# The row maxima of an attention block: negated and split after the transposition instead of before it

### What is the reference?

```python
qp = layernorm(x) @ Wq.T
k, v = split(ctx_512 @ Wkv_expand.T, 2)
scores = where(causal, einsum('bhqd,bhkd->bhqk', qh, kh) / sqrt(32), lowest)
o = einsum('bhqk,bhkd->bhqd', softmax(scores), vh)
x = x + tanh(g_xattn[0]) * (o @ Wout.T)
# quant_dequant: one step per row, max|v| / 127
gate, up = split(quant_dequant(layernorm(x)) @ quant_dequant(w_gate_up).T, 2)
x = x + tanh(g_ffn[0]) * (quant_dequant(silu(gate) * up) @ quant_dequant(w_down).T)
```

### What does the change do?

The maxima are transposed as they are, in float32, 16 columns per block of rows instead of 32. ScalarE's copy out of PSUM multiplies by -1 and rounds to the high part; VectorE then makes the low part from the same PSUM bank and that high part. The two transfers into `heads` each wait for their own part. `negate` on VectorE, with its two operations, is gone. All queues are put into another order; the steady slot's part of that is shown in its core, the opening and the ending are left out.

```diff
-        nm = keep("nm", [P, ST, 2, NHEAD], F32R)
-        nmT = keep("nmT", [2 * NHEAD, S], F32R)
+        nmT = keep("nmT", [NHEAD, 2, S], F32R)
...
 # ScalarE
-                        act.activation(nmT[:], psum[0:2 * NHEAD, 0, 0:S], ACT.Copy).then_inc(s["mt_copied"], 1)
+                        act.activation(nmT[:, 0, :], psum[0:NHEAD, 0, 0:S], ACT.Copy, scale=-1.0).then_inc(s["mt_copied"], 1)
-                def move_rows(X):
-                        act.wait_ge(s["mt_copied"], X + 1)
+                def move_rows(X, part):
+                        act.wait_ge(s["mt_split" if part else "mt_copied"], X + 1)
...
 # VectorE
-                def negate(X):
-                        dve.wait_ge(s["max_done"], 2 * NHEAD * (X + 1))
-                        wait_for(dve, s["mt_done"], X)
-                        dve.tensor_scalar(nm[:, :, 0, :], mx[:, X % 2, :, :], -1.0, None, ALU.mult).then_inc(s["nm_hi"], 1)
-                        dve.wait_ge(s["nm_hi"], X + 1)
-                        dve.scalar_tensor_tensor(out=nm[:, :, 1, :], in0=mx[:, X % 2, :, :], scalar=-1.0,
-                                                 in1=nm[:, :, 0, :].bitcast(F32), op0=ALU.mult,
-                                                 op1=ALU.subtract).then_inc(s["nm_lo"], 1)
+                def split_rows(X):
+                        dve.wait_ge(s["mt_copied"], X + 1)
+                        wait_for(dve, s["m_moved"], 2 * DMA * X)
+                        dve.scalar_tensor_tensor(out=nmT[:, 1, :], in0=psum[0:NHEAD, 0, 0:S], scalar=-1.0,
+                                                 in1=nmT[:, 0, :].bitcast(F32), op0=ALU.mult,
+                                                 op1=ALU.subtract).then_inc(s["mt_split"], 1)
...
 # TensorE, maxima_rows
-                        pe.wait_ge(s["nm_lo"], X + 1)
+                        pe.wait_ge(s["max_done"], 2 * NHEAD * (X + 1))
-                            last = pe.transpose(psum[0:2 * NHEAD, 0, t * P:(t + 1) * P],
-                                                nm[:, t, :, :].rearrange("p a h -> p (a h)").bitcast(F32), ident[:])
+                            last = pe.transpose(psum[0:NHEAD, 0, t * P:(t + 1) * P], mx[:, X % 2, t, :], ident[:])
...
 # GpSimd, slot(b)
                     select(b, 5)
+                    add_blocks(b, 5)
+                    low_t(b + 3, 0)
                     select(b, 6)
+                    add_blocks(b, 6)
+                    select(b, 7)
+                    add_blocks(b, 7)
                     low_t(b + 3, 1)
-                    select(b, 7)
-                    add_blocks(b, 5)
-                    add_blocks(b, 6)
-                    add_blocks(b, 7)
...
 # ScalarE, slot(b)
                     copy_t(b + 3, 1)
+                    exps(b, 7)
                     copy_u(b, 0)
-                    exps(b, 7)
...
 # VectorE, slot(b)
-                    negate(b + 1)
+                    split_rows(b + 1)
                     residual(b - 1, 0)
+                    weigh_rows(b + 2)
+                    residual(b - 1, 1)
                     measure(b - 1, 0)
-                    residual(b - 1, 1)
-                    measure(b - 1, 1)
-                    weigh_rows(b + 2)
+                    reciprocals(b)
+                    split_reciprocals(b)
...
-                    reciprocals(b)
-                    split_reciprocals(b)
+                    measure(b - 1, 1)
...
 # TensorE, slot(b)
                     scores(b + 1, 12)
+                    score_pair(b, 6)
                     scores(b + 1, 13)
                     transposed(b + 3, 1)
-                    score_pair(b, 6)
                     output(b - 1, 0, 1)
                     scores(b + 1, 14)
+                    score_pair(b, 7)
                     scores(b + 1, 15)
-                    score_pair(b, 7)
```

More of the change, by code:

```diff
@@ L413, in opening @@
                     spread_q_lo(1, 0)
-                    spread_q_hi(1, 1)
+                    load_weights(1)
                     spread_k_hi(1, 0)
                     spread_k_lo(1, 0)
+                    spread_k_lo(1, 1)
                     spread_q_lo(1, 1)
+                    spread_k_hi(1, 1)
+                    spread_q_hi(1, 1)
                     load_rows(3)
-                    spread_k_lo(1, 1)
+                    spread_q_hi(1, 2)
+                    spread_q_lo(1, 2)
@@ L430, in opening @@
                     load_weights(2)
+                    spread_q_lo(2, 0)
                     spread_q_hi(2, 0)
                     spread_q_hi(2, 1)
+                    spread_k_lo(2, 0)
                     move_weights(1)
-                    spread_q_lo(2, 0)
+                    load_rows(4)
+                    spread_q_hi(2, 2)
+                    spread_k_hi(2, 0)
+                    spread_q_hi(2, 3)
+                    spread_k_hi(2, 1)
+                    spread_k_lo(2, 1)
                     spread_q_lo(2, 1)
-                    spread_q_hi(2, 2)
@@ L451, in slot @@
+                    spread_k_hi(b + 1, 3)
+                    move_weights(b + 1)
                     store_x1(b - 2)
-                    spread_k_hi(b + 1, 3)
-                    spread_k_lo(b + 1, 3)
+                    spread_q_hi(b + 2, 0)
+                    spread_q_hi(b + 2, 1)
+                    load_residual(b - 1)
+                    spread_k_hi(b + 2, 0)
                     load_context(b + 3)
-                    load_residual(b - 1)
-                    move_weights(b + 1)
+                    spread_q_lo(b + 2, 0)
@@ L501, in ending @@
                     turn(1)
+                    load_x(5)
+                    load_x(6)
+                    load_x1(1)
                     turn(2)
+                    store_xq(B - 3)
                     store_xq(B - 2)
-                    store_x1(B - 1)
[L505 to L509, removed]
+                    load_x(7)
+                    turn(3)
+                    load_x1(2)
+                    store_out(0)
+                    store_out(1)
+                    turn(4)
+                    store_x1(B - 1)
                     store_xq(B - 1)
@@ L938, in copy_rows @@
                         wait_for(act, s["m_moved"], 2 * DMA * X)
-                        act.activation(nmT[:], psum[0:2 * NHEAD, 0, 0:S], ACT.Copy).then_inc(s["mt_copied"], 1)
-                def move_rows(X):
+                        act.activation(nmT[:, 0, :], psum[0:NHEAD, 0, 0:S], ACT.Copy, scale=-1.0).then_inc(s["mt_copied"], 1)
+                def move_rows(X, part):
                     if present(X):
-                        act.wait_ge(s["mt_copied"], X + 1)
+                        act.wait_ge(s["mt_split" if part else "mt_copied"], X + 1)
                         wait_for(act, s["st_done"], PAIRS * (X - 1))
-                        for part in range(2):
-                            act.dma_start(qs[3 * HD + part:3 * HD + part + 1, X % 2, :, :].bitcast(F32),
-                                          nmT[NHEAD * part:NHEAD * (part + 1), :].bitcast(F32)).then_inc(s["m_moved"], DMA)
+                        act.dma_start(qs[3 * HD + part:3 * HD + part + 1, X % 2, :, :].bitcast(F32),
+                                      nmT[:, part, :].bitcast(F32)).then_inc(s["m_moved"], DMA)
                 def copy_steps():
@@ L1019, in opening @@
                     copy_t(3, 0)
+                    copy_u(0, 0)
                     exps(0, 6)
                     high_t(3, 1)
+                    exps(0, 7)
                     copy_t(3, 1)
-                    exps(0, 7)
-                    copy_u(0, 0)
                     copy_rows(1)
-                    move_rows(1)
+                    move_rows(1, 0)
+                    move_rows(1, 1)
+                    weights(2)
                     copy_v(2, 0)
-                    weights(2)
                     copy_u(0, 1)
                 def slot(b):
-                    norm2(b - 2, 0)
                     exps(b, 0)
                     copy_v(b + 1, 1)
-                    norm2(b - 2, 1)
-                    high_q(b + 2, 0)
-                    exps(b, 1)
-                    high_o(b - 1, 0)
-                    norm1(b + 3, 0)
-                    exps(b, 2)
-                    high_q(b + 2, 1)
-                    exps(b, 3)
-                    norm1(b + 3, 1)
-                    high_o(b - 1, 1)
+                    exps(b, 1)
+                    norm2(b - 2, 0)
+                    high_o(b - 1, 0)
+                    high_q(b + 2, 0)
+                    high_q(b + 2, 1)
+                    exps(b, 2)
+                    norm1(b + 3, 0)
+                    norm1(b + 3, 1)
+                    exps(b, 3)
+                    norm2(b - 2, 1)
                     high_k(b + 2, 0)
                     copy_k(b + 2, 0)
+                    high_k(b + 2, 1)
                     exps(b, 4)
-                    high_k(b + 2, 1)
+                    high_o(b - 1, 1)
                     copy_k(b + 2, 1)
@@ L1121, in ending @@
                     silu(4, 2)
```

(102 more changed lines are left out.)

313 lines of the change are left out of this document (139 added, 174 removed).

### What did one profiled run look like?

The page is one execution under the profiler, slowest core; times in us unless marked ns, Lnnn a source line. Parts: engine busy times, 40 slices in busy tenths (PEclk is TensorE's granted clock), DMA queues, the critical chain, the costliest instruction groups (busy, mean ns, idle before and its releaser), DMA issues. The chain is left out here.

```text
span 736.4 us, 17040 instructions
## 1 busy us (share of the span) xinstructions
PE 707.3 (96%) x5401; PEld 510.6 (69%) x5401; DVE 628.7 (85%) x1900; ACT 411.9 (56%) x626; POOL 568.1 (77%) x763
## 2 busy tenths in 40 slices
PE   3989999999999999999999999999999999999996
PEld 3877878878879879888888887665444444444442
DVE  5677888888988889888889887869999999999994
ACT  5457666657667667667576664264444343443431
POOL 6448667787787887787787867388798988888884
PEclk9999999999999999999999999999999999999999
DMA  9897966867877877678678859982556675665757
GB/s 251 200 227 195 257 155 216 242 159 213 230 199 202 214 210 225 181 216 236 153 232 231 210 143 212 252 179 78 116 141 140 147 163 129 151 136 142 159 121 207
DMA packets 137983, 137.59 MB, mean 187 GB/s; under 512 B 90381, under 2 KB 99879, under 8 KB 137767
## 3 DMA queue, kind: packets, MB, share of 16 engines
q1 hardware_dynamic: 136832, 135.97, 71.9%
q10 hardware_dynamic: 1063, 0.54, 0.4%
HBM read 40.24 MB, written 25.31 MB: 89 GB/s over the span
## 5 line engine op out<-in xcount | busy, mean ns | idle before, releaser
L1222 DVE CUSTOM_DVE_ANT_0 junk<-psum,mask 128x128 f32<-128x128 f32 (+1 forms) x512 | 153.0, 353 | 52.8 <-PE psum L1621 51.0
L2075 PE MATMUL psum<-w1q,xqb 128*128 128x512 bf16 (+1 forms) x768 | 158.8, 362 | 0.6 <-DMA xqb<-xq_scratch 0.4
L924 ACT ACTIVATE prob<-psum 128x768 f32<-128x768 f32 x128 | 103.8, 811 | 77.8 <-PE psum L1714 76.8
L798 POOL TENSOR_TENSOR hidden<-hidden 128x512 f32<-128x512 f32 (+1 forms) x94 | 110.6, 1195 | 25.7 <-ACT hidden L1134 24.2
L2075 PEld LDWEIGHTS psum<-w1q,xqb 128*128 128x128 bf16 x768 | 73.8, 98 | 80.5 <-issue 3.0
L615 POOL TENSOR_SCALAR_AFFINE_SELECT prob<-prob 128x512 f32<-128x512 f32 x128 | 83.9, 661 | 48.6 <-ACT prob L924 47.7
L1139 ACT ACTIVATE hidden<-hidden,round_bias,hinv 128x1408 f32<-128x1408 f32 x31 | 48.4, 1562 | 113.5 <-DVE hinv L1539 113.5
L623 POOL TENSOR_TENSOR prob<-prob 128x256 f32<-128x256 f32 x128 | 92.3, 736 | 2.0
L2085 PE MATMUL psum<-w2q,hqT 128*128 128x512 bf16 x341 | 78.5, 379 | 0.0
L1668 PE MATMUL psum<-xT_hi,wq_hi 128*128 128x256 f32 x256 | 74.7, 292 | 1.2 <-POOL xT_lo L630 1.2
L1621 PE MATMUL psum<-heads 96*128 96x256 f32 x256 | 73.7, 334 | 0.0
(11 more groups left out here) (131 smaller groups left out, 1812.2 us busy)
## 6 DMA issues: line engine op xcount, KB each, us to landing
heads<-k_hi SPq DMA_DIRECT2D x128, 128.0 KB, 3.9
heads<-q_hi SPq DMA_DIRECT2D x128, 128.0 KB, 3.5
xln<-x_dram SPq DMA_DIRECT2D x16, 512.0 KB, 4.1
heads<-k_lo SPq DMA_DIRECT2D x64, 128.0 KB, 4.0
heads<-q_lo SPq DMA_DIRECT2D x64, 128.0 KB, 3.8
x<-x_dram SPq DMA_DIRECT2D x16, 512.0 KB, 3.9
x_scratch<-x SPq DMA_DIRECT2D x16, 512.0 KB, 4.8
x1b<-x_scratch SPq DMA_DIRECT2D x32, 256.0 KB, 3.3
```

What stands on the lines that cost most here:

```text
L798: pool.tensor_tensor(up[t % 3][:, o], gate[t % 3][:, o], up[t % 3][:, o], ALU.mult).then_inc(f["prod_done"], 1)
L924: act.activation(prob[:, g % 2, pair % 2, 0:CAUSAL // P].rearrange("p k h q -> p h k q"), psum[:, 2:4, 0:CAUSAL].rearrange("p h (k q) -> p ...
L1222: dve.tensor_tensor_reduce(junk[:, n % 2, 0:w], psum[:, h % 2, cols], m, 1.0, LOWEST, ALU.add, ALU.max, mx[:, X % 2, t, h:h + 1]).then_inc ...
L2075: last = pe.matmul(psum[:, bank, 0:w], xqb[:, t % 4, k, :], w1q[:, k, half * I + o:half * I + o + w], start=(k == 0), stop=(k == KH - 1))
```

### What were the times without the change?

| what | value |
| --- | --- |
| median of 3 runs | 739.61 us (739.6 to 741.44) |
| the profiled execution's own time | 738.22 us |
| its span in the trace | 736.4 us |
| TensorE (PE) busy | 707.3 us, 96% |
| weight loads (PEld) busy | 510.6 us, 69% |
| VectorE (DVE) busy | 628.7 us, 85% |
| ScalarE (ACT) busy | 411.9 us, 56% |
| GpSimd (POOL) busy | 568.1 us, 77% |
| first and last copy of the transposed maxima | at 47.7 and 470.7 us |

### What happened to the run time?

Run time went up by 0.54%.

The kernel became slower: 743.97 us in the median of 20 runs (739.42 to 747.8), against 739.75 us of the kernel before in as many runs of the same comparison. The ratio is 1.0054, with a 95% interval of 1.0034 to 1.0074. The profiled execution took 744.78 us, its span is 743.0 us.

A forecast was written before the change was run, and what follows sets the result against it. TensorE was taken to set the attention part's time, busy 83.59 of 84.00 us at full clock. From 739.6 us, 4.6 for the negation wait and 1.5 for earlier additions, opening and ending gave about 733.5 us, range 726.5 to 740.

The forecast's parts named there:

- TensorE's wait for the negated maxima: Before the transposition in attention: 4.6 us in 14 places, predicted to go almost wholly, as the transposition needs only the maxima.
- the step from this wait to 4.6 us of time: In the sum, the whole 4.6 us of TensorE's wait for the negated maxima was subtracted from 739.6 us.
- such a wait only at the weighing behind the transposition: TensorE's 0.37 us wait there for GpSimd's added blocks would grow by what is saved if nothing else moved.
- earlier additions: The exponential and the additions before the weighing were said to come earlier in ScalarE's and GpSimd's queues.
- A gain of 1 to 2 us: Over all batches, taken for the earlier exponential and additions and for opening and ending together; 1.5 in the sum.
- The sum: For the whole kernel: 739.6 - 4.6 - 1.5, about 733.5 us.
- The round trip on VectorE: Waits for transposition (0.40) and ScalarE's copy (0.37) start the residual about 1 us later, mostly taken up by an existing wait.
- The strongest rival: VectorE's late reciprocals cost TensorE about 0.6 us more in 14 slots; 743 us; chance of over 0.3% slower 0.13.

### Why was the prediction wrong?

The forecast was 733.5 us, faster; the kernel became slower by 0.54%, 743.97 against 739.75 us. The main cause of the measured outcome is the new order of the queues in opening and ending: with the new way of the maxima and the new order of the steady slot alone the kernel took 739.57 us, 0.9996 of before, and with all orders new 1.0054 of before, and 1.0034 when it was run once more. That is 2.8 to 4.3 us for the two orders. The new ending alone took 742.58 us and the new opening alone 741.55 us, against 739.57 us with neither. For the ending the intervals of the ratios lie apart, for the opening they overlap.

The loss comes together with a lower granted clock of TensorE. The mean over the runs was 0.997 before, 0.998 with the new way and slot alone, and 0.990 to 0.992 for the change. A clock lower by 0.005 to 0.0075 over 743 us is, as an estimate, 3.7 to 5.6 us of TensorE's work at full speed, which is enough for the loss. Compared at the same clock, 0.993 to 0.995, 21 runs of before took 741.6 us in the mean and 11 of the change 741.2 us (the standard errors are 0.3 and 0.6 us): no difference is left that these runs could show. That is a companion of the loss and not yet its cause, as a wait costs time by itself, too: the new way in the old order of the slot, with TensorE waiting in every slot, took 751.4 us in a run at 0.995.

In the opening the profiles show what goes with a fall. Five executions of the same instructions took 100.8 us from the first scores to the fourth copy of the maxima with no fall of the clock, 102.8 and 102.9 us with one, 104.4 and 105.8 us with two; with the old opening it was 100.5 us with none and 102.1 us with one. The clock was 0.50 in the middle of a fall and 0.72 in the window of 6 us around it. Products that start 0.12 us apart at full clock start 0.21 us apart there. The Trainium skill, page "TensorE: Matmul & The Clock Gate", section "Terms", prices a throttled stretch at its length times the share of the clock that is withheld. By that rule of the Trainium skill, the 0.28 of the clock withheld over 6 us come to an estimate of 1.7 us for one fall. The trace agrees for the old opening (1.6 us) and lies above the estimate in the new one (2.0 and 2.1 us).

What brings the falls is not shown. In the ending the change moved the values of the last batch away from a place where they had covered a wait for VectorE's normalised part. Moved back, the mean clock was 0.996, and three idle products in that place brought it to 0.996 as well, against 0.990 to 0.992 unaltered; so the work in that place bears on the clock. But in the profiles of both kernels the clock still fell in the ending, and their times, 1.0026 and 1.0027 of before, cannot be told from the change's own 1.0034. In the opening five idle products in the first two waits left the kernel at 744.67 us and 0.991, and the same waits came with and without a fall. How much of the loss is clock and how much waiting is not separated either.

Point by point:

- TensorE's wait for the negated maxima "should go almost wholly": it did, from 4.6 us in 14 places to 0.9 us in 2. But the step from this wait to 4.6 us of time failed. The steady slot went from 28.77 to 28.69 us, and 11 slots gave 0.8 us: of the 0.37 us saved at the transposition 0.28 us were waited for at the first weighing of the slot, which came to wait for GpSimd's added blocks (from 0.15 to 0.43 us between the two products). The prediction feared such a wait only at the weighing behind the transposition, which stayed at 0.33 us from product to product, and counted on earlier additions. At the first weighing the addition became longer instead, 1.2 us for 0.74 us, as it now runs beside VectorE's making of the low part of the output.
- A gain of 1 to 2 us was taken for the earlier additions "and for the opening and ending together": this is the step that turned the sign. No row stood behind it for the orders of opening and ending, and they cost 2.8 to 4.3 us.
- The sum held TensorE's clock at full, as read from one profile of before, and had no term for it. It was 0.997 in the mean over the runs of before and 0.990 to 0.992 after the change.
- The round trip on VectorE was taken to be absorbed, as VectorE had to wait for TensorE soon after anyway. With the new order of the slot that holds: the residual starts 1.2 us behind the start of the transposition in the slot shown, against 1.8 us before. Alone it does not: the new way in the old order took 752.64 us, with TensorE waiting 5.5 us in 13 places for the reciprocals. The prediction looked only as far as VectorE's next operation, the residual, and the reciprocals stand further down its queue.
- The strongest rival named just that, late reciprocals, at 743 us. Its number came near the measured time by luck, by another road: after the change TensorE waits for the reciprocals 0.3 us in one place.

### What carries over to other kernels?

When a wait is taken away on the engine that sets the time, look for the next thing that engine waits for within the same period: the steady gain is the difference of the two, here 0.08 of 0.37 us. Look also at what runs beside the work that is waited for, as a new order can make an operation longer and not only move it. When an engine gets a round trip to wait for in the middle of its queue, follow its queue to the last result that the critical engine needs before the period ends, and put what is not needed soon behind that result. And where work is moved away from a place at which TensorE waits for another engine, price the place it leaves as well. Compare the granted clock over many runs, and against runs of before taken beside them, before a difference of half a per cent is put down to instructions: the same change came out at 1.0054 and at 1.0034 of before.

### What did the runs show of the hardware that was not expected?

- The same instructions met no, one or two falls of TensorE's clock in their first 133 us from one execution to the next. The runs of one kernel spread with the clock: before, 739.0 us in the mean of 21 runs at a clock of 0.999 or 1.000, and 741.6 us in 21 runs at 0.993 to 0.995.
- The length of TensorE's two waits before 31 us does not tell whether the clock falls there. With the new opening it fell behind idle times of 0.50 and 0.79 us, and held behind 0.51 and 0.78 us and behind 0.51 and 1.07 us. With the old opening it held behind 0.62 and 0.27 us in one profile and fell behind the same two in another.
- An addition on GpSimd of 128 x 256 took 0.74 us by itself and 1.18 to 1.25 us where VectorE subtracted one 128 x 512 tile from another at the same time: so in 19 slots of two kernels, while in the 11 slots where the two lay one behind the other it took 0.74 us.
- Idle products put ahead of a wait are only free where that wait is there: three in the ending vanished in a wait of 0.82 us, six before the fifth scores of the opening cost 0.6 of their 1.4 us, and thirteen further on cost 3.0 of their 3.1 us in a profile without a fall.
- Halving the transposed columns from 32 to 16 made nothing faster: the two transposing products take 0.38 us together against 0.38 to 0.40 us before, and ScalarE's copy of 16 x 256 takes the 0.37 us of 32 x 256.
